# Expert weights split ahead of time: low parts kept in SBUF, rounded high parts fetched for every slot by a casting transfer

## The diff under test

- `w_exp` is divided. `w_down` holds the down weights of all experts. `w_low` (rounded type) holds the low parts of all experts' gate and up weights.
- During attention, for each expert, SyncE loads the raw gate and up weights into two buffers (in the room of the last two experts' down weights). GpSimd fetches the same weights again by a transfer into the rounded type, straight into `w_low`, and then subtracts in place: raw minus rounded.
- In the expert stage GpSimd fetches each slot's gate and up weights from HBM, 2 x 512 KB, rounded by the transfer, into one of two buffers (`w_hi` and `w_lo` of the attention).
- All 23 slots make three passes. `xsT`, `g_high`, `u_high`, `g_low` and `u_low` go. TensorE takes the low part's address from a register.
- `fill_ends` for the odd experts goes from GpSimd to ScalarE, and the orders of instructions on the engines are changed in many places.

```diff
-        w_exp = sb("w_exp", [P, E * EW])
+        w_low = sb("w_low", [P, E * GU], F32R)
+        w_down = sb("w_down", [P, E * DW])
+        raw = [w_down[:, (E - 2 + i) * DW:(E - 1 + i) * DW] for i in range(2)]
...
-        wx_hi, wx_lo = [w[:].rearrange("p c e -> p (c e)")[:, 0:GU] for w in (w_hi, w_lo)]
+        wx = [w[:].rearrange("p c e -> p (c e)")[:, 0:GU] for w in (w_hi, w_lo)]
...
+            def load_raw(e):
+                if e == 0:
+                    sp.wait_ge(sem("w_qk"), 4)
+                    sp.wait_ge(sem("w_v"), 2)
+                    sp.wait_ge(sem("w_o"), 2)
                 for i, w in enumerate((gate_w, up_w)):
+                    reached(sp, "up_low" if i else "gate_low", KC * e)
+                    sp.dma_start(raw[i].rearrange("p (c f) -> p c f", c=KC),
+                                 w[e, :, :].rearrange("(c p) f -> p c f", p=P)).then_inc(sem("up_raw" if i else "gate_raw"), 16)
...
+            def round_weights(name, w, start, e):
+                reached(pool, f"{name}_low", KC * (e - 1))
+                settle(pool)
+                pool.dma_start(w_low[:, e * GU + start:e * GU + start + KF].rearrange("p (c f) -> p c f", c=KC),
+                               w[e, :, :].rearrange("(c p) f -> p c f", p=P)).then_inc(sem(f"{name}_round{e % 2}"), 16)
...
+            def low_weights(name, i, e, c):
+                if c == 0:
+                    pool.wait_ge(sem(f"{name}_raw"), 16 * (e + 1))
+                    pool.wait_ge(sem(f"{name}_round{e % 2}"), 16 * (e // 2 + 1))
+                place = w_low[:, e * GU + i * KF + c * F:e * GU + i * KF + (c + 1) * F]
+                nc.gpsimd.tensor_tensor(place, raw[i][:, c * F:(c + 1) * F], place.bitcast(F32), ALU.subtract).then_inc(sem(f"{name}_low"), 1)
+
+            def fetch(s):
+                if s.known():
+                    pool.wait_ge(sem("slot_w"), 1 if s.index() < EARLY else 2)
+                settle(pool)
+                e = nc.gpsimd.value_load(slot_e[0:1, bass.ds(s.index(), 1)], min_val=0, max_val=(E - 1) * KC)
...
+                freed(pool, "up_ps", s)
+                for i, w in enumerate((gate_w, up_w)):
+                    settle(pool)
+                    pool.dma_start(wx[s.half][:, i * KF:(i + 1) * KF].rearrange("p (c f) -> p c f", c=KC),
+                                   w.rearrange("e (c p) f -> p (e c) f", p=P)[:, bass.ds(e, KC), :]).then_inc(sem(f"{'up' if i else 'gate'}_in{s.half}"), 16)
...
             for n in range(1, NP - 1):
                 q_decayed(n + 1)
+                gate_low(n, 0)
+                gate_low(n, 1)
+                up_low(n, 0)
+                if n + 2 < NP:
+                    ln1_root(n + 2)
+                    round_gate(n + 2)
+                ln2_root(n - 1)
+                round_up(n + 1)
                 if n - 2 >= 0:
                     sort(n - 2)
+                up_low(n, 1)
                 token_numbers(n - 1)
-                if n + 2 < NP:
-                    ln1_root(n + 2)
-                ln2_root(n - 1)
...
-            expert_pipeline(act, [(g_high, 1), (hT_out, -1), (h_silu, 0), (xsT_out, 1), (u_high, 1), (x1_out, 0)])
+            expert_pipeline(act, [(hT_out, -1), (h_silu, 0), (xsT_out, 1), (x1_out, 0)])
...
-            expert_pipeline(dve, [(g_low, 1), (xs_low, 1), (hidden, 0), (keep_few, 0), (combine, -1), (u_low, 1)])
+            expert_pipeline(dve, [(hidden, 0), (xs_low, 1), (keep_few, 0), (combine, -1)])
...
+            def split_passes(dst, s, high, low_start):
                 for c in range(KC):
+                    nc.tensor.matmul(dst, xs_hi[s.half][:, c, :], high[:, c * F:(c + 1) * F], start=(c == 0), stop=False)
+                ready(pe, "xs_low", s)
                 for c in range(KC):
+                    nc.tensor.matmul(dst, xs_lo[s.half][:, c, :], high[:, c * F:(c + 1) * F], start=False, stop=False)
                 for c in range(KC):
+                    ins = nc.tensor.matmul(dst, xs_hi[s.half][:, c, :], w_low[:, bass.ds(low_start + c * F, F)], start=False, stop=(c == KC - 1))
                 return ins
...
             def gate2(s):
-                w = None if split(s) else weights_of(pe, nc.tensor.value_load, s)
+                held[s.index() if s.known() else "this"] = weights_of(pe, nc.tensor.value_load, s)
                 ready(pe, "xsT", s)
+                landed(pe, "gate_in", s)
...
+                split_passes(SB[0], s, wx[s.half][:, 0:KF], offset(s) * 2).then_inc(sem("gate2_ps"), 1)
```

More of the change, by code:

```diff
@@ L48, in lightning_block @@
     ROWS = E * ROOM + P
-    GU = 2 * KC * F
-    EW = GU + FC * D
+    KF = KC * F
+    GU = 2 * KF
+    DW = FC * D
     LOGIT, MEAN, ROOT, PROB, TOK, ROW = D, D + E, D + E + 1, D + E + 2, D + E + 3, D + E + 4
@@ L57, in lightning_block @@
     LATE = SLOTS - EARLY
-    assert N == 2 * P and D == 2 * P and F == 512 and H * HD == D and HD == 16
+    assert N == 2 * P and D == 2 * P and F == 512 and H * HD == D and HD == 16 and DW == KF == KC * 2 * D
     x_rows = x.rearrange("b (t p) d -> b p t d", p=P)
@@ L298, in _ @@
             load_x(2)
+            load_x(3)
+            load_raw(0)
             for n in range(NP):
[L300 to L304, removed]
+                if n + 1 < E:
+                    load_raw(n + 1)
+                if n < E - 2:
+                    load_down(n)
+                if n >= 1 and n + 3 < NP:
+                    load_x(n + 3)
+            load_down(E - 2)
+            load_down(E - 1)
             def load_xs(s):
@@ L356, in _ @@
             nc.gpsimd.tensor_scalar(dist[:], dist[:], 0.0, None, ALU.max).then_inc(sem("dist"), 1)
[L358 to L364, removed]
             def heads_constants():
@@ L473, in sort, with round_gate, round_up, gate_low @@
                                             in_=pay[p % 2][:, t, :], in_offset=None).then_inc(sem(f"sorted{p % 2}"), 16)
+            def round_gate(e):
+                round_weights("gate", gate_w, 0, e)
+            def round_up(e):
+                round_weights("up", up_w, KF, e)
+            def round_weights(name, w, start, e):
[3 more added lines that the diff above has]
+                               w[e, :, :].rearrange("(c p) f -> p c f", p=P)).then_inc(sem(f"{name}_round{e % 2}"), 16)
+            def gate_low(e, c):
+                low_weights("gate", 0, e, c)
+            def up_low(e, c):
+                low_weights("up", 1, e, c)
+            def low_weights(name, i, e, c):
[9 more added lines that the diff above has]
+                e = nc.gpsimd.value_load(slot_e[0:1, bass.ds(s.index(), 1)], min_val=0, max_val=(E - 1) * KC)
+                if s.known() and s.index() < 2:
+                    reached(pool, "q_ps", NP)
+                    reached(pool, "k_ps", NP)
+                    reached(pool, "v_ps", 2 * NP)
+                freed(pool, "up_ps", s)
[3 more added lines that the diff above has]
+                                   w.rearrange("e (c p) f -> p (e c) f", p=P)[:, bass.ds(e, KC), :]).then_inc(sem(f"{'up' if i else 'gate'}_in{s.half}"), 16)
             def store(s):
@@ L480, in store @@
                                         oob_is_err=False).then_inc(sem(f"stored{s.half}"), 16)
+            heads_constants()
+            ln1_root(0)
             spans()
             clear_means()
-            heads_constants()
-            ln1_root(0)
+            round_gate(0)
             ln1_root(1)
             causal(0)
+            round_gate(1)
             causal(1)
+            routing_constants()
+            ln1_root(2)
+            q_decayed(0)
+            gate_low(0, 0)
             table_constants()
-            q_decayed(0)
@@ L490, in _ @@
-            ln1_root(2)
-            routing_constants()
+            gate_low(0, 1)
+            round_up(0)
+            round_gate(2)
+            up_low(0, 0)
             q_decayed(1)
+            round_up(1)
+            up_low(0, 1)
             for n in range(1, NP - 1):
                 q_decayed(n + 1)
+                gate_low(n, 0)
[6 more added lines that the diff above has]
+                round_up(n + 1)
@@ L495, in _ @@
                 if n - 2 >= 0:
                     sort(n - 2)
+                up_low(n, 1)
                 token_numbers(n - 1)
-                if n + 2 < NP:
-                    ln1_root(n + 2)
-                ln2_root(n - 1)
+            gate_low(NP - 1, 0)
+            gate_low(NP - 1, 1)
             sort(NP - 3)
+            up_low(NP - 1, 0)
+            up_low(NP - 1, 1)
+            fetch(slot(0))
             token_numbers(NP - 2)
+            fetch(slot(1))
             ln2_root(NP - 2)
-            ln2_root(NP - 1)
@@ L505, in _ @@
             token_numbers(NP - 1)
             sort(NP - 2)
+            fetch(slot(2))
+            ln2_root(NP - 1)
+            fetch(slot(3))
             store(slot(0))
+            fetch(slot(4))
             sort(NP - 1)
-            fill_ends()
             store(slot(1))
+            fetch(slot(5))
             store(slot(2))
```

(177 more changed lines are left out.)

81 lines of the change are left out of this document (30 added, 51 removed).

## The computation

```python
def ffn(hidden_states, router_w, gate_w, up_w, down_w):      # gate_w, up_w: 8 x 256 x 512; down_w: 8 x 512 x 256
    route = sigmoid(x @ router_w)
    max_ind = argmax(route, axis=1)
    max_prob = take_along_axis(route, max_ind[:, None], axis=1)
    for e in range(8):
        h = silu(x @ gate_w[e]) * (x @ up_w[e])
        out = out + where((max_ind == e)[:, None], h @ down_w[e], 0.0)
    return out * max_prob

x = x + attention(layernorm(x))
x = x + ffn(layernorm(x), router_w, gate_w, up_w, down_w)
```

## Where the time went without the edit

| what | value |
|---|---|
| median of 3 runs | 283.31 us (283.02 to 283.65) |
| the profiled execution's own time | 284.46 us |
| its span in the trace | 282.8 us |
| TensorE matmul busy | 263.0 us (93%) |
| TensorE weight load busy | 209.0 us (74%) |
| VectorE busy | 198.6 us (70%) |
| ScalarE busy | 143.9 us (51%) |
| GpSimd busy | 79.9 us (28%) |
| mean granted TensorE clock | 0.986 |
| HBM read / written | 18.93 / 6.45 MB |

### One profiled run, no edit

The page is one execution under the profiler, slowest core; times in us unless marked ns, Lnnn a source line. Parts: engine busy times, 40 slices in busy tenths (PEclk is TensorE's granted clock), DMA queues, the critical chain, the costliest instruction groups (busy, mean ns, idle before and its releaser), DMA issues.

```text
span 282.8 us, 6878 instructions
## 1 busy us (share of the span) xinstructions
PE 263.0 (93%) x2048; PEld 209.0 (74%) x2049; DVE 198.6 (70%) x513; ACT 143.9 (51%) x304; POOL 79.9 (28%) x157
## 2 busy tenths in 40 slices
PE   5999999999999999997988997999999999999980
PEld 5897979787887978785635554588788788788860
DVE  7958487978888797869655612478868868868820
ACT  2654627355353537250234222577677577577530
POOL 5083113250606152413013721131131131121121
PEclk9999999999999999998999999999999999999996
DMA  7723304426181752341101341011111111121100
GB/s 203 249 76 118 129 3 127 134 104 198 46 257 39 263 165 100 131 133 42 42 0 40 135 157 57 20 61 52 29 58 39 28 54 35 42 65 40 35 0 0
DMA packets 18715, 24.78 MB, mean 88 GB/s; under 512 B 2769, under 2 KB 13410, under 8 KB 18690
## 3 DMA queue, kind: packets, MB, share of 16 engines
q1 hardware_dynamic: 15456, 19.18, 21.5%
q0 software_dynamic: 2112, 4.99, 4.9%
q10 hardware_dynamic: 1122, 0.30, 0.5%
HBM read 18.93 MB, written 6.45 MB: 90 GB/s over the span
## 4 chain that ended last, share of the span: by engine, by line
PE 77%; DVE 7%; issue 7%; DMA 2%; ACT 2%; SPq 2%; POOL 1%; DVEq 0%; ACTq 0%; POOLq 0%
PE OT L1536 12%; PE S L1241 8%; PE S L1337 6%; PE S L1468 6%; PE S L1471 6%; PE S L1474 6%; PE AO L1398 5%; PE OT L1362 4%; PE XT L1241 4%; PE S L1521 3%; DVE probs L880 3%; PE XT L1376 3%; PE AO L1414 2%; PE S L1500 2%; PE S L1290 2%
## 5 line engine op out<-in xcount | busy, mean ns | idle before, releaser
L478 POOL DMA_INDIRECT out<-kT,tok_u x23 | 24.9, 1085 | 90.0 <-DVE kT L1100 89.4
L1536 PE MATMUL OT<-w_exp,qb 128*128 x184 | 44.1, 382 | 1.3 <-ACT qb L682 0.8
L880 DVE TENSOR_TENSOR probs<-S,decay 128x1024 f32<-128x1024 f32 x32 | 37.8, 1218 | 4.6 <-PE S L1337 4.4
L1536 PEld LDWEIGHTS OT<-w_exp,qb 128*128 128x128 f32 x184 | 33.2, 190 | 6.1 <-issue 2.3
L1081 DVE TENSOR_TENSOR w_lo<-w_exp,w_hi 128x1024 fp32r<-128x1024 f32 x17 | 20.8, 1225 | 22.1 <-ACT w_hi L661 22.1
L661 ACT ACTIVATE w_hi<-w_exp 128x1024 fp32r x17 | 18.0, 1059 | 25.1 <-PE S L1474 25.1
L1468 PE MATMUL S<-w_hi,xT 128*128 128x512 f32 x68 | 25.5, 455 | 0.0
L682 ACT ACTIVATE qb<-S 128x512 f32<-128x512 f32 x23 | 13.5, 586 | 22.4 <-PE S L1521 22.4
L1093 DVE SCALAR_TENSOR_TENSOR probs<-S,vx,probs 128x512 f32<-128x512 f32 x23 | 17.1, 744 | 8.2 <-PE S L1513 6.6
L1471 PE MATMUL S<-w_hi,xT_low 128*128 128x512 f32 x68 | 21.4, 396 | 0.5 <-DVE xT_low L1073 0.5
L1362 PE MATMUL OT<-probs,vx 128*32 128x128 f32 x512 | 21.1, 288 | 0.4
(11 more groups left out here) (245 smaller groups left out, 580.3 us busy)
## 6 DMA issues: line engine op xcount, KB each, us to landing
w_exp<-in_L_ffn_gate_w SPq DMA_DIRECT2D x8, 512.0 KB, 3.6
w_exp<-in_L_ffn_up_w SPq DMA_DIRECT2D x8, 512.0 KB, 5.2
w_exp<-in_L_ffn_down_w SPq DMA_DIRECT2D x8, 512.0 KB, 6.5
vx<-sorted_rows SPq DMA_DIRECT2D x23, 134.0 KB, 2.1
xin<-in_L_attn_x SPq DMA_DIRECT2D x8, 256.0 KB, 2.7
sorted_rows<-pad_row POOLq DMA_DIRECT2D x5, 134.0 KB, 2.4
sorted_rows<-pad_row SPq DMA_DIRECT2D x4, 134.0 KB, 2.7
out<-kT,tok_u POOLq DMA_INDIRECT x23, 2.5
```

Of the source, the lines that this page charges most:

```text
L478: pool.indirect_dma_start(out=out_rows, out_offset=bass.IndirectOffsetOnAxis(ap=tok_u[s.half][:, 0:1], axis=0), in_=yo[s.half], in_offset= ...
L880: nc.vector.tensor_tensor(probs[t][:, c, :, :].rearrange("p (j a) s -> p j (a s)", a=2), S[:, :].rearrange("p (j x) -> p j x", j=4)[:, :, ...
L1536: ins = nc.tensor.matmul(OT[:, 0:D], hT[s.half][:, c, :], w_exp[:, bass.ds(w + GU + c * D, D)], start=(c == 0), stop=(c == FC - 1))
```

## Timing with the edit

Run time went up by 12.3%.

| | before | after |
|---|---|---|
| median time | 283.16 us (282.83 to 283.65) | 318.22 us (316.35 to 320.75) |
| ratio | | 1.1233, 95% interval 1.1197 to 1.1269 |
| profiled execution: time, span | 284.46 us, 282.8 us | 316.35 us, 314.8 us |
| mean granted TensorE clock | 0.986 | 0.971 |
| HBM read | 18.93 MB | 51.43 MB |

A forecast was written before the change was run, and what follows sets the result against it. TensorE was taken to bound steady attention and expert slots. 283.3 - 1.5 (early slots) + 1.7 (register work) + 1.5 (GpSimd in attention) = 285.0 us, range 279.5 to 297; faster 0.40, same 0.08, slower 0.52.

The forecast's parts named there:

- TensorE sets the pace in attention and slots, so the work that leaves ScalarE and VectorE buys nothing.: Steady attention and expert slots: TensorE busy 14.93 of 15 and 30.00 of 30 us, so relieving ScalarE and VectorE gains nothing.
- Slots 0 to 5 gain 4.1 us of matmuls, of which 1.5 us reach the end.: First expert slots: rounded matmuls save 0.7 us a slot, 4.1 us in all, mostly turned idle; 1.5 us off the total.
- Register loads and addresses on TensorE cost 0.1 us a slot.: Expert slots: two register loads and four register addresses a slot on TensorE add 1.7 us over 17 slots.
- GpSimd's added work costs 1.5 us in attention.: Attention: four added subtractions, up to 5.9 us a pair, nearly fill GpSimd in 13 us; in-order waits add 1.5 us.
- A slot's 1.3 MB takes 4.2 us of transfer time against a slot of 5.2 us, so it fits.: Expert slots: at 315 GB/s transfers fit with little to spare if rounding costs no rate; half rate means far above 300 us.

## Afterwards

### Why the prediction missed the size

The forecast was 285.0 us, range 279.5 to 297; measured were 318.2 us. The direction was right, the size was not.

**Main cause: the weights fetched for the slots hold up the loads of rows.** The change fetches 1 MB of weights a slot from HBM at the moment when the buffers come free, which is also when the next 134 KB of rows are loaded. The row load then lands after 3.0 to 5.4 us (median 3.7) in place of 2.0 to 2.1, and TensorE waits for it. With these transfers cut to an eighth from slot 2 on the kernel took 303.4 us (ratio 1.071), 14.8 us less; rows landed in 2.5 us and a slot took 5.37 us, against 6.23 with the change and 5.32 before. In that kernel GpSimd's closing DRAIN was 2.9 us longer than with the change (8.41 against 5.55 us), so an estimate of what the slots' transfers cost is 17.7 us, half of the 35. From 193 to 295 us of the changed kernel six row loads make 29.6 us of the chain of waits, two stores of finished slots 6.4 us, the weights themselves nothing. With all bytes kept but each slot's weights sent only after its rows had landed, rows landed in 2.0 us, though that kernel took 369 us because GpSimd's added wait held back its stores.

**Second cause: GpSimd's subtractions.** With 8 columns in place of 512 the kernel took 312.2 us, some 6 us less. Two kernels without most of the raw loads, which differ up to slot 2 in these subtractions alone, turned slot 0's rows at 148.92 and 142.55 us: 6.4 us between them.

Step by step:

- *TensorE sets the pace in attention and slots, so the work that leaves ScalarE and VectorE buys nothing.* Held as far as the work goes that left: VectorE fell from 198.6 to 172.8 us and ScalarE from 143.9 to 116.0, and with the slots' transfers cut to an eighth a slot was no shorter than before (5.37 against 5.32 us), with TensorE busy 88.4 of 90 us. In the changed kernel itself TensorE no longer set the pace: it was busy 79.8 of 90 us of slots.
- *Slots 0 to 5 gain 4.1 us of matmuls, of which 1.5 us reach the end.* Failed. From slot 0's rows to slot 6's it took 42.2 us before and 44.9 us after, and still 42.2 us in the kernel with slots' transfers, subtractions and raw loads all cut. Two waits took the gain. The first products had to wait for weights that can be asked for only after the early table: they landed at 152.78 us, so the gate product began 2.9 us after the rows were turned (2.4 before), and most of it ran at the lower clock level, 0.85 us a pass in place of 0.47, at a granted clock of 0.63 from 152 to 156.5 us. And slot 4's rows, issued at 175.80 beside weight transfers and padding rows, landed after 6.09 us: from slot 3's rows to slot 4's it took 10.0 us, 5.8 before. From 182.0 to 186.8 us the granted clock was 0.50. In the timeline of the kernel after, the eight matmuls of a down product beside their usual time:

```profile
172.17 1.92 PE L1590 MATMUL OT<-w_down,qb 128*128 x8
...
181.93 0.69 PE L1550 MATMUL S<-ident,vx 128*128 128x128 f32 x2 [3.67 <-DMA vx<-sorted_rows]
182.41 3.62 PE L1590 MATMUL OT<-w_down,qb 128*128 x8
```

  3.62 us in place of 1.92, right after an idle time of 3.67 us: the lower level, 1.2 GHz in place of 2.4, and a granted clock of 0.89 for the whole stretch from 170 to 200 us.
- *Register loads and addresses on TensorE cost 0.1 us a slot.* If anything too high: with the slots' transfers cut to an eighth, and all register work kept, a slot was 0.05 us longer than before, 0.8 us over 16 slots against the 1.7 us in the sum.
- *GpSimd's added work costs 1.5 us in attention.* Too small: the subtractions alone cost some 6 us, as above. The forecast also took a pair for 13 us, while the last pair's x was turned at 110.61 and the one before at 95.18: a pair took 15.4 us. Even so GpSimd was fuller than its added work suggests. In the kernel without most of the raw loads its instructions, with the gaps between them, follow each other in the chain for the whole pair, and the table step, the roots and the sort of each pair stand behind subtractions of 1278 ns. The added raw loads alone cost nothing in the total that was measured: without those of experts 2 to 7 it took 318.0 us. But they held up the small load of x as the slots' weights did the rows: it landed in 4.5 to 6.8 us, and in 2.7 to 3.2 us when it was issued ahead of them.
- *A slot's 1.3 MB takes 4.2 us of transfer time against a slot of 5.2 us, so it fits.* This is the step that failed most: the sum holds no wait for it, and it cost 14.8 us by the measured times, 17.7 by the estimate above. The rate was right: GpSimd's transfers, most of them rounding, moved 36.95 MB in 38.5% of 315 us, 305 GB/s, against 322 for the plain queue (19.18 MB in 18.9%), so rounding costs nearly no rate, and the DMA engines were busy 0.64 of the time from 200 to 230 us. But a share below one says nothing about one small transfer that a chain waits for. What should have been priced is the landing of the rows behind 1 MB. As an estimate, that is up to 1 MB at 305 GB/s, 3.4 us, on top of 2.1: 5.5 us, near the 5.1 to 5.5 us of the slowest loads behind slot 6.

The Trainium skill, "DMA: Bandwidth & Descriptors", section "Queues, rings and completion order", says that each DMA engine goes round between the queues that have work, a packet at a time. An estimate by that rule, with equal bytes at each turn, is that the rows share the engines with the weights until they are through: 134 KB of weights go beside them, 0.4 us at 305 GB/s over the 2.1 us alone. This case's trace does not bear that estimate out, with 5.20 us; the measurement decides. How the turns were divided no run here shows.

What stays open: 14 us of the 35 remain with slot transfers, subtractions and raw loads cut together. Some 2.9 us of them the change itself does not have: the closing DRAIN of GpSimd took 8.41 us in that kernel, 5.55 with the change and 3.68 before; why it grew was not found. The profiled execution of that kernel took 294.57 us, below its median of 297.06, and its span is 10.2 us over the one before. Of these, 3.5 us are there when the last pair begins, 5.0 us at slot 0's rows and still at slot 6's, 5.5 us at slot 22's, and the rest is the DRAIN. In its attention TensorE itself makes the chain, 15.8 us a pair against 15.4. The changed orders of instructions were not tried apart. One place to look is the end of attention: in the changed kernel two steps of the early table on VectorE each stand behind a decay product of 1.2 us (they start at 143.09 and 144.32 us); in the kernel before they ran at 132.12 and 132.33, ahead of both products. Nor was a third row buffer tried, which might take the rows off this path. Loading x ahead of the raw weights gave 314.8 us with an interval that nearly touches the change's, so whether it helps is not settled.

### What to carry to other kernels

When a change adds bulk transfers, do not stop at bytes over rate: look for the small load or store that the loop waits for, ask whether it is issued at the same moment, and add the bulk's time to its landing. Data that must be fetched after a decision made late (here a slot's expert) needs its full transfer time between decision and use; data already resident needs none. A kernel that leaves work out can also grow elsewhere: compare its end as well as the part that was cut. Work moved to an engine with a low busy share still delays whatever stands behind it in that engine's order.

### What the runs showed of the hardware

- A transfer from GpSimd that rounds fp32 ran at about the rate of a plain one: 305 against 322 GB/s over the whole kernel, and a slot's 512 KB of gate weights landed in 3.7 to 3.8 us (medians of its two buffers), against 3.6 us for the plain load of before.
- A 134 KB load on SyncE's queue, issued 0.4 us after the second of two 512 KB transfers on GpSimd's, landed in 5.20 us, 0.5 us before the second of them; with no weights under way it landed in 2.0 us. The two queues did not shield it.
- Idle times of some microseconds were followed by stretches at the lower clock level: TensorE was busy 5.65 of the 10 us up to 182.0 us, and the granted clock from 182.0 to 186.8 us was 0.50. Over executions of the changed kernel the mean was 0.961 to 0.971 at 320.75 to 316.35 us.
- GpSimd's closing DRAIN, which ends the span, took 3.68 us in the kernel before, 5.55 us in the change and 8.41 us in the two kernels whose slot transfers were cut to 16 partitions, with the last DMA packet already through. What sets its length was not found.
